# Recurrence of a time-mixing layer: high and low halves of the values stacked on 64 rows, bonus terms on VectorE, the context of two sequences projected in the channel mixing

### What is the reference?

```python
# 32 heads of 16 channels; k, v, w, r are (sequence, token, head, channel)
def step(s, inp):
    k_l, v_l, w_l, r_l = inp
    a = k_l[..., :, None] * v_l[..., None, :]
    out = jnp.einsum('bhs,bhst->bht', r_l, faaaa * a + s)     # faaaa * a: the bonus
    s_new = a + w_l[..., None] * s
    return (s_new, out)
_, outs = jax.lax.scan(step, s0, seq)
...
x = x + y * g @ Wo.T                    # y: outs, normalised per head
xc = _ln(x, ln2_w, ln2_b)               # channel mixing
...
rr = jax.nn.sigmoid(xr2 @ fWr.T); kk = jnp.square(jax.nn.relu(xk2 @ fWk.T))
x = x + rr * (kk @ fWv.T)
...
h = jnp.concatenate([x, latents], axis=1)                     # perceiver; here x is the context
kv = (h @ kv_w + kv_b).reshape(b, p + k_len, NH, DH, 2)
```

### What does the change do?

Five things change.

- The shifted values v of a tile are no longer taken from the tile in SBUF. Twelve DMAs a tile read them from DRAM, 32 rows each, so that each 32 rows of v lie twice, one copy above the other. ScalarE rounds both copies and multiplies by a column of signs (`sign`: 1 on rows 0 to 31, -1 on 32 to 63, and so on); GpSimd adds `v_low`, which is 0 on the first rows and v on the second. `v_pair` then has the high part on 32 rows and the low part on the next 32, and one matmul of 64 rows does what two of 32 rows did.
- The bonus is no longer evicted by ScalarE, weighed by GpSimd and added by four identity matmuls: VectorE multiplies it with v out of PSUM (`weigh_bonus`) and adds it to the sums while it writes y (`add_bonus`).
- The projection of context sequence 14 (of 0 to 15) leaves the last tile of the recurrence; sequences 14 and 15 are both projected in the first channel mixing.
- For the memory, `w_fv` shares its place with the context buffers. It is loaded and split later, beside `w_q`.
- The loads of v, of `w_fv` and of `w_q`, and the stores of context keys and values are placed anew in the order of SyncE.

```diff
--- before.py
+++ after.py
...
@@ -239,16 +240,20 @@
         ring = [sb(f"ring{n}", [P, 4, GT]) for n in range(RING)]
         y_out = sb("y_out", [P, 2, GT])
         rk, bonus = (sb(n, [P, GT]) for n in ("rk", "bonus"))
+        v_dup, v_low = (sb(n, [P, HALF, GT]) for n in ("v_dup", "v_low"))
+        v_hi = sb("v_hi", [P, HALF, GT], F32R)
+        v_pair = [sb(f"v_pair{p}", [P, HALF, GT], F32R) for p in range(2)]
+
+        w_ctx = [mem.split(n, [P, CT, C]) for n in ("w_ck", "w_cv")]
+        assert mem.word <= w_off_at
+        mem.at(w_fv_at)
+        ctx_s = [mem.split(f"ctx{p}", [P, CT, CTXE]) for p in range(2)]
+        k_out = [sb(f"k_out{m}", [P, CTXP]) for m in range(CT)]
+        v_out = [sb(f"v_out{p}", [P, C]) for p in range(2)]
+        assert mem.word <= rec_out_end
+        mem.at(rec_out_end)
         f_ones = sb("f_ones", [P, CT, P])
-        v_hi2, v_lo2 = ([sb(f"{n}{p}", [P, GT], F32R) for p in range(2)] for n in ("v_hi2_", "v_lo2_"))
         pick_r = sb("pick_r", [P, 4, P], F32R)
-
-        w_ctx = [mem.split(n, [P, CT, C]) for n in ("w_ck", "w_cv")]
-        k_out = [sb(f"k_out{m}", [P, CTXP]) for m in range(CT)]
-        assert mem.word <= w_off_at
-        mem.at(w_q_at)
-        ctx_s = [mem.split(f"ctx{p}", [P, CT, CTXE]) for p in range(2)]
-        v_out = [sb(f"v_out{p}", [P, C]) for p in range(2)]
 
 
         mem.at(phase_at)
...
@@ -524,6 +529,19 @@
             def load_ctx(s):
                 sp.dma_start(ctx_s[s % 2][2][:, :, 0:CTX], ctxT[s].rearrange("c p n -> p c n")).then_inc(h_in[s % 2].sem, 16)
 
+            def load_values(T):
+
+                g, ct = divmod(T, CT)
+                sp.wait_ge(v_pads_set.sem, v_pads_set.per)
+                if T > 0:
+                    sp.wait_ge(v_lo_set.sem, T)
+                for i in range(4):
+                    src = rec_mid[1, ct, 32 * i:32 * i + 32, g * GT:(g + 1) * GT - 1]
+                    for d in range(2):
+                        row = 64 * (i % 2) + 32 * d
+                        sp.dma_start(v_dup[row:row + 32, i // 2, 1:GT], src).then_inc(v_in.sem, 16)
+                    sp.dma_start(v_low[row:row + 32, i // 2, 1:GT], src).then_inc(v_in.sem, 16)
+
             def store_ctx_keys(s, m):
                 sp.wait_ge(ctx_kept.sem, ctx_kept.at(s, m + 1))
                 sp.dma_start(k_mid[s, :, m, :], k_out[m]).then_inc(ck_stored.sem, 16)
@@ -545,23 +563,28 @@
                         sp.wait_ge(y_stored[p].sem, 32 * (GROUPS - 1))
                     sp.dma_start(y_s[2], group_cols(y_mid, 0)).then_inc(yg_in.sem, 16)
 
+            load_values(0)
             sp.wait_ge(rec_stored.sem, 80 * GROUPS)
             for m in range(2):
                 sp.dma_start(w_ctx[m][2], rows(w_kv[m])).then_inc(weights_in[5 + m].sem, 16)
             for s in range(2):
                 load_ctx(s)
-            for n in range(4):
+            for n in range(3):
                 sp.dma_start(w_off_s[n][2], rows(w_off[n])).then_inc(weights_in[n].sem, 16)
 
             for T in range(TILES):
+                if T + 1 < TILES:
+                    load_values(T + 1)
                 if 2 <= T < SEQS:
 
                     sp.wait_ge(ctx_full.sem, ctx_full.at(T - 2))
                     load_ctx(T)
-                if T > 0:
+                if 0 < T < TILES - 1:
                     for m in range(CT):
                         store_ctx_keys(T - 1, m)
+                if T > 0:
                     store_y(T - 1)
+                if 0 < T < TILES - 1:
                     for n in range(3):
                         store_ctx_values(T - 1, n)
             store_y(TILES - 1)
@@ -599,12 +622,24 @@
             load_gate(0)
             load_x3(0)
             for m in range(CT):
+                store_ctx_keys(SEQS - 2, m)
+            store_ctx_values(SEQS - 2, 0)
+            load_yg(1)
+            for n in (1, 2):
+                store_ctx_values(SEQS - 2, n)
+            for m in (0, 1):
                 store_ctx_keys(SEQS - 1, m)
-            load_yg(1)
+            load_x3(1)
+            for m in (2, 3):
+                store_ctx_keys(SEQS - 1, m)
             for n in range(3):
                 store_ctx_values(SEQS - 1, n)
+
+            sp.wait_ge(ck_stored.sem, 16 * CT * SEQS)
+            for p in range(2):
+                sp.wait_ge(cv_stored[p].sem, 16 * (2 - p) * SEQS)
+            sp.dma_start(w_off_s[3][2], rows(w_off[3])).then_inc(weights_in[3].sem, 16)
             sp.dma_start(w_off_s[4][2], rows(w_q)).then_inc(weights_in[4].sem, 16)
-            load_x3(1)
             for g in range(GROUPS - 2):
                 store_x3(g)
                 load_yg(g + 2)
@@ -811,10 +846,9 @@
                     pe.wait_ge(v_lo_set.sem, T + 1)
                 if U > 0:
                     pe.wait_ge(scanned.sem, scanned.at(U - 1, h + 1))
-                for i in (2 * h, 2 * h + 1):
-                    rows_i = slice(32 * i, 32 * i + 32)
-                    mm(bank[i][:, 0:GT], pick_r[rows_i, q, :], v_hi2[T % 2][rows_i, :], start=True, stop=False)
-                    last = mm(bank[i][:, 0:GT], pick_r[rows_i, q, :], v_lo2[T % 2][rows_i, :], start=False, stop=True)
+                for j in range(2):
+                    rows_j = slice(64 * j, 64 * j + 64)
+                    last = mm(bank[2 * h + j][:, 0:GT], pick_r[rows_j, q, :], v_pair[T % 2][rows_j, h, :], start=True, stop=True)
                 last.then_inc(vals_full.sem, 1)
 
             def sum_states(X):
@@ -825,17 +859,13 @@
                 pe.wait_ge(weighed.sem, X + 1)
                 col = P - HPT - HPT * q
                 for i in range(4):
-                    last = mm(bank[4][32 * i:32 * i + 32, 0:GT], window[:, col:col + 32], ring[X % RING][:, i, :], start=q == 0, stop=False)
-                if q == 3:
-                    pe.wait_ge(bonus_ready.sem, T + 1)
-                    for i in range(4):
-                        last = mm(bank[4][32 * i:32 * i + 32, 0:GT], ident[:, 32 * i:32 * i + 32], bonus, start=False, stop=True)
+                    last = mm(bank[4][32 * i:32 * i + 32, 0:GT], window[:, col:col + 32], ring[X % RING][:, i, :], start=q == 0, stop=q == 3)
                 last.then_inc(summed.sem, 1)
 
             def sum_bonus(T):
                 pe.wait_ge(rk_ready.sem, T + 1)
                 if T > 0:
-                    pe.wait_ge(bonus_out.sem, T)
+                    pe.wait_ge(bonus_ready.sem, T)
                 mm(bank[5][:, 0:GT], f_ones[:, T % CT, :], rk, start=True, stop=True).then_inc(bonus_full.sem, 1)
 
             def claim_ctx(s, i):
@@ -887,7 +917,7 @@
                 if U < ALL_UNITS:
                     for h in range(HALF):
                         spread_values(U, h)
-                        if U >= QUADS:
+                        if QUADS <= U < ALL_UNITS - QUADS:
                             context(U // QUADS - 1, U % QUADS * HALF + h)
                 if U >= SUM_LAG:
                     sum_states(U - SUM_LAG)
...
@@ -954,7 +984,8 @@
                 if n is not None:
                     y_var(n)
                 if g is None:
-                    ctx_keys(SEQS - 1, 1)
+                    ctx_keys(SEQS - 2, 1)
+                    ctx_keys(SEQS - 2, 2)
                 if g is not None:
                     for ct in (2, 3):
                         project(r2, g, ("fk", ct), w_off_s[2], ct, xk_s)
@@ -962,18 +993,21 @@
                     y_back(n)
                 if g is not None:
                     pe.wait_ge(kk_lo_set.sem, kk_lo_set.at(g))
+                    if g == 0:
+                        pe.wait_ge(off_lo.sem, off_lo.at(0, 4))
                     for ct in range(CT):
                         project(r2, g, ("fv", ct), w_off_s[3], ct, kk_s)
                 if g is None:
-                    ctx_keys(SEQS - 1, 2)
-                    ctx_keys(SEQS - 1, 3)
+                    ctx_keys(SEQS - 2, 3)
+                    ctx_values(SEQS - 2, 0, (0, 1, 2, 3))
 
                     pe.wait_ge(off_lo.sem, off_lo.at(0, 1))
                 if n is not None:
                     y_project(n)
                     mean_2(n)
                 if g is None:
-                    ctx_values(SEQS - 1, 0, (0, 1, 2, 3))
+                    for i in (1, 2):
+                        ctx_values(SEQS - 2, i, (0, 1, 2, 3))
                 if g is not None:
                     if g == 0:
                         pe.wait_ge(off_lo.sem, off_lo.at(0))
@@ -983,14 +1017,16 @@
                 if n is not None:
                     var_2(n)
                 if g is None:
-                    for i in (1, 2):
+                    for m in range(CT):
+                        ctx_keys(SEQS - 1, m)
+                    for i in range(3):
                         ctx_values(SEQS - 1, i, (0, 1, 2, 3))
                 if g is not None:
                     for ct in (2, 3):
                         project(r2, g, ("q", ct), w_off_s[4], ct, kk_s)
 
             channel_mixing(None, 0)
```

(141 more changed lines are left out.)

### Where does the old version spend its time?

One profiled execution on the slowest core, in us unless ns is written; L12 is line 12 of the kernel. 1 busy time (PEld: TensorE's weight loads), 2 busy tenths in 40 slices (PEclk: granted clock), 3 DMA queues, 4 the chain that ended last, 5 costly groups with the idle time before them and its releaser, 6 DMA issues.

```text
span 1896.8 us, 26576 instructions
## 1 busy us (share of the span) xinstructions
PE 1731.5 (91%) x10864; PEld 1354.3 (71%) x10864; DVE 1033.3 (54%) x1403; ACT 698.4 (37%) x1487; POOL 521.2 (27%) x262
## 2 busy tenths in 40 slices
PE   4799999599999999989889779999999869999998
PEld 2678878366666666568778757777766658989998
DVE  3535624688888888655654526666665433422221
ACT  2333343322322233233432436766655422211211
POOL 0513404677777777300000100001000001111111
PEclk7688798699999999899899889999987669999999
DMA  4021113533443343331120253443322340101010
GB/s 158 18 88 52 70 69 121 211 111 107 140 130 110 109 138 93 97 98 53 35 87 18 79 158 80 116 107 95 104 70 76 115 167 1 36 34 69 0 35 18
DMA packets 115294, 164.59 MB, mean 87 GB/s; under 512 B 25520, under 2 KB 95792, under 8 KB 115184
## 3 DMA queue, kind: packets, MB, share of 16 engines
q1 hardware_dynamic: 113376, 161.41, 26.9%
q10 hardware_dynamic: 1808, 1.62, 0.3%
HBM read 106.46 MB, written 56.56 MB: 86 GB/s over the span
## 4 chain that ended last, share of the span: by engine, by line
PE 82%; DVE 6%; issue 4%; ACT 3%; POOL 2%; DMA 2%; SPq 0%; DVEq 0%; POOLq 0%; ACTq 0%
PE ps_all L728 18%; PE ps_all L730 16%; PE ps_all L729 16%; PE ps_all L1056 8%; PE ps_all L1042 4%; PE ps_all L1072 3%; PE ps_all L828 3%; PE ps_all L1123 2%; PE ps_all L816 2%; PE ps_all L817 1%; PE ps_all L759 1%; PE ps_all L1076 1%; DVE pT L1885 1%; POOL mixed_raw L1554 1%; DMA res_in<-x_mid 1%
## 5 line engine op out<-in xcount | busy, mean ns | idle before, releaser
L1605 POOL TENSOR_TENSOR ring<-ring,rec_in 128x1600 f32<-128x1600 f32 x64 | 232.3, 3630 | 103.3 <-DVE ring L1737 103.2
L1737 DVE TENSOR_TENSOR_SCAN ring<-rec_in,ps_all 128x400 f32<-128x400 f32 x256 | 238.7, 974 | 8.5
L1453 ACT ACTIVATE probs<-ps_all,row_min 100x463 f32<-100x463 f32 x256 | 162.7, 647 | 120.7 <-DVE row_min L1880 120.7
L1880 DVE TENSOR_REDUCE row_min<-ps_all 100x2 f32<-100x926 f32 x128 | 137.7, 1117 | 109.9 <-PE ps_all L1045 109.9
L1056 PEld LDWEIGHTS ps_all<-heads_sb,probs 100*121 100x121 f32 x1024 | 135.6, 204 | 70.3 <-issue 35.5
L1728 DVE TENSOR_TENSOR ps_all<-rec_in,ps_all 128x792 f32<-128x792 f32 x128 | 124.7, 975 | 108.8 <-ACT ps_all L1271 108.6
L1056 PE MATMUL ps_all<-heads_sb,probs 100*121 100x100 f32 x1024 | 156.3, 301 | 19.0 <-DVE pT L1885 15.9
L1640 POOL TENSOR_TENSOR hid_hi<-hid,one 128x400 fp32r<-128x400 f32 x64 | 54.6, 854 | 383.3 <-ACT hid L1524 383.3
L1944 DVE TENSOR_TENSOR hid_lo<-hid,hid_hi 128x400 fp32r<-128x400 f32 x64 | 36.8, 575 | 200.8 <-POOL hid_hi L1640 200.8
L1524 ACT ACTIVATE hid<-ps_all,vec 128x400 f32<-128x400 f32 x64 | 38.1, 595 | 259.0 <-PE ps_all L730 259.0
L1554 POOL TENSOR_TENSOR mixed_raw<-mixed_raw,ext 128x1600 f32<-128x1600 f32 x16 | 67.7, 4263 | 207.8 <-DVE mixed_raw L1691 207.8
(11 more groups left out here) (287 smaller groups left out, 4280.7 us busy)
## 6 DMA issues: line engine op xcount, KB each, us to landing
rec_mid<-rec_out SPq DMA_DIRECT2D x16, 800.0 KB, 3.6
rec_in<-rec_mid SPq DMA_DIRECT2D x16, 800.0 KB, 4.8
k_mid<-k_out SPq DMA_DIRECT2D x64, 181.5 KB, 1.9
v_mid<-v_out SPq DMA_DIRECT2D x48, 242.0 KB
key_sb<-k_mid SPq DMA_DIRECT2D x16, 726.0 KB
val_sb<-v_mid SPq DMA_DIRECT2D x16, 726.0 KB
ctx_raw<-ctxT SPq DMA_DIRECT2D x16, 722.0 KB, 5.1
w_raw<-w_mlp SPq DMA_DIRECT2D x8, 1024.0 KB, 11.0
```

Of the source, the lines that this page charges most:

```text
L1453: af(probs[M % 2 * 4 + a][0:LEN, 0:KEYS], bank[a][0:LEN, 0:KEYS], ACT.Exp, bias=row_min[0:LEN, M % 2, a:a + 1], scale=-1.0, accum_out=row_ ...
L1605: tt(ring[U % RING], ring[U % RING], spread(rec_in[T % CT][:, 2, :], 1, 4), ALU.mult).then_inc(weighed.sem, 1)
L1737: last = v.tensor_tensor_scan(ring[U % RING][:, i, :], w, bank[i][:, 0:GT], 0.0, ALU.mult, ALU.add)
L1880: v.tensor_reduce(row_min[0:LEN, M % 2, 2 * h:2 * h + 2], ps_all[0:LEN, 2 * h:2 * h + 2, 0:KEYS], mybir.AxisListType.X, ALU.min).then_inc( ...
```

### How fast was the old version?

| | before |
|---|---|
| median of 3 runs | 1900.61 us (1883.39 to 1900.92) |
| the profiled execution's own time | 1898.58 us |
| its span | 1896.8 us |
| granted TensorE clock, mean | 0.913 |
| PE / DVE / ACT / POOL busy | 91% / 54% / 37% / 27% |
| recurrence | about 340 to 785 us of the span |
| first channel mixing | about 785 to 846 us |
| chain that ended last | PE 82%, DVE 6%, issue 4%, ACT 3% |

### What was expected?

TensorE was taken to limit the recurrence, VectorE close behind, the two nearly tying after the change (24.4 against 23.8 us a tile). Terms -24 - 3 + 11 + 5 = -11 us gave 1889 us, with 1868 to 1914 holding it 8 times in 10.

### What happened to the run time?

The edit cost 1.7% of the run time.

| | before | after |
|---|---|---|
| median | 1898.45 us (4 runs, 1883.39 to 1900.92) | 1929.22 us (4 runs, 1921.8 to 1933.0) |
| ratio, 95% interval | | 1.0171 [1.0117, 1.0226] |
| span of the profiled execution | 1896.8 us | 1931.0 us |
| granted TensorE clock, mean | 0.913 | 0.903 |

The kernel became slower by 1.7%, 31 us. The forecast was 1889 us. Of the 13 runs of the kernel before that the experiments are compared with, one was a slow one (2728.33 us at a granted clock of 0.549), and no ratio uses it.

The account below looks back on a forecast made before the run.

Parts of the forecast that it names:

- TensorE limits the tiles before, VectorE close behind: Recurrence of the kernel before: TensorE takes 6.74 us a unit, 27.0 us a tile; VectorE is busy 5.66 us of a unit.
- Spreading v by products of 64 rows in place of 32: Recurrence, TensorE: two products of 64 rows take 0.33 us for four of 32 at 0.56 us, saving 1.8 us a tile.
- the bonus on VectorE: Recurrence: identity products leave TensorE, saving 0.8 us a tile; VectorE gains two operations, about 1.2 us a tile.
- ScalarE's new wait for v: Recurrence: twelve loads of the next v, issued six or so microseconds ahead of use, cost an allowed 0.9 us a tile.
- the -24 us of the tiles: Recurrence: 1.7 us saved a tile, left after ScalarE's wait, over 14 tiles makes 24 us.
- -3 for the last tile: Last tile of the recurrence: without context it falls to VectorE's pace, saving 3 us more.
- The start costs 11 us: Start: v of the second tile queues behind 6.5 MB with ScalarE blocked, so the first context product comes about 11 us later.
- The moved context costs 5 us: Channel mixing: the moved context sequence, an estimated 17 us of TensorE, mostly fills waits there; 5 us remain.
- The strongest way to the other side: Recurrence: twelve small loads land late, ScalarE holds start states and evictions 3 us more a tile; kernel ends near 1925 us.

### Why was the prediction wrong?

The forecast was 1889 us, 9 us less than the kernel before; measured were 1929.22 us, 31 us more.

**The main cause of the outcome: the tiles of the recurrence became a closed loop through SyncE's program order, 27.7 us long, so the work taken off TensorE gained nothing.** In each tile SyncE waits for y, stores it, loads the next tile, issues the first store of context values (landing after 5.3 us), waits for the eviction that this frees, stores it, and issues twelve small loads of the next tile's values v (5.0 us to the last, 1.9 us to land) that ScalarE needs before it can go on. VectorE then needs 11.4 us to the next y. The sum is 27.6 us. Three runs opened this loop at different places: with v loaded for the first tile only, a tile took 25.1 us; with the same loads of v issued a tile ahead, right behind the first value store, 25.3 us and 1889.07 us in all; with the loads of v left and that value store issued ahead of the store of y, 25.2 us and 1892.28 us in all. In all three TensorE was busy for at least 249.3 of the 250 us from 450 us on; in the change as it is, which took 1929.22 us, for 276.5 of 300 us.

Point by point:

1. *TensorE limits the tiles before, VectorE close behind.* Right. With the bonus part alone on the kernel before, the tile fell from 27.2 to 26.5 us and the kernel to 1885.24 us, ratio 0.9937 [0.9913, 0.9961].
2. *Spreading v by products of 64 rows in place of 32 saves TensorE 1.8 us a tile, and the bonus on VectorE 0.8 us.* Nearly right. Two products of 64 rows hold TensorE 0.38 us (636.63 to 637.01 us) where four of 32 rows held it 0.56 us, so 8 x 0.18 = 1.4 us. With the loop open by leaving out the later loads of v the tile is 25.1 us, against 26.5 us with the bonus part alone: the same 1.4 us.
3. *ScalarE's new wait for v costs 0.9 us a tile.* This is the step that failed. The wait was forecast and its place named (issued where the context load stood), but it was priced as a delay added to a tile, and the -24 us of the tiles rest on that. The 0.9 us ought to have been found by following the wait round the tile: load issue to next y to value store to load issue. That gives the loop's length, which a faster TensorE does not shorten. The stretch of the tiles changed by -0.8 us in place of -27 us (-24, and -3 for the last tile). In the last interval, nearly without context, the 3 us did come: 23.6 us where 27.2 us stood.
4. *The start costs 11 us.* It cost 19.8 us. The mechanism was right and the size too small: v of the first tile spreads at 348.2 us in place of 341.7 us, 6.5 us later, and v of the second lands only at 368 us, behind the weights, with ScalarE blocked on it for 18.6 us. With v loaded for the first tile only, 12.0 of the 19.8 us were gone. The second wait alone is thus as long as the forecast for both. GpSimd, which takes the low part of the context weights and so releases the first context product, only hands the delay on: it begins at 385.2 us in place of 365.4 us, but in both kernels 7.5 to 7.8 us after ScalarE has rounded these weights.
5. *The moved context costs 5 us.* From the last y to the first fr product it was 3.4 us: the context did fill waits. But `w_fv`, loaded late since the context buffers lie on it, was not in the sum. It made TensorE wait 8.3 us ahead of the fv products (a term that the forecast put at nothing), and the stretch from fr to fv grew from 25.9 to 35.8 us. With its low part computed earlier on VectorE that stretch fell to 30.9 us.
6. *The strongest way to the other side* was named: the small loads hold ScalarE by 3 us more a tile, 1925 us. The tiles lost 2.4 to 2.6 us against those of the three runs with the loop open, and the time came out at 1929.22 us. The chance of 0.18 given to a loss above 1% was too small, since the same reading of SyncE's order that found this path was not carried to its end.

The Trainium skill, page "DMA: Bandwidth & Descriptors", section "Rules for kernel authors", advises to coalesce many small transfers, as under 64 KB one pays mostly overhead. The trace agrees: each load of v is 49.9 KB, holds SyncE 0.42 us and lands 1.9 us after issue at the median of `v_low`, where a load of 800 KB of the tile (`rec_in`) lands after 4.9 us; twelve of the small ones take some 5.5 us of SyncE a tile. The same page of the Trainium skill, section "Issuing engines are not separate DMA queues", calls the sequencer's time to initiate a DMA usually small relative to the DMA itself. The trace agrees for one load, 0.42 us against 1.9 us. Here twelve are issued one behind another and the next step needs them all, so the issue (5.0 us to the last) was the longer part and the landing of the last added 1.92 us.

### What carries over to other kernels?

A transfer that is added to an in-order queue engine is to be followed round the whole period, and not priced as a delay: what does it wait for, what waits for it, and does that lead back to its own issue? If the sum round that circle (here 27.6 us) exceeds the period of the limiting engine (here about 25 us), savings on that engine are worth nothing until a link of the circle is moved; here moving either of two was enough. A store that frees a buffer should not stand in the queue behind a wait for something that comes later (here 5.5 us behind y).

### What was not expected of the hardware?

On SyncE, a DMA of 32 rows (49.9 KB) held the queue 0.42 us, as long as one of 128 rows and 1 MB (0.42 us for `w_ck` at 343.8 us), so here its bytes did not set the cost of an issue. It was not constant either: at the start, behind several megabytes already issued, one issue held SyncE 4.14 us (`w_fr` at 346.8 us). Two matmuls of 64 rows were not half of four of 32 rows, but 0.38 us against 0.56 us at a granted clock of 1.00: 0.19 us each against 0.14 us, so halving their number saved a third.
